# ScalarE sums and f stores reordered in the head, and stores issued behind the landed copies of a turn

### What does this kernel compute?

```python
x = x + _L0_conv_ref(_gn(x), ...)
x = x + _L1_conv_ref(_gn(x), ...)

# in _L0_conv_ref, on the normalized image:
f = relu(einsum('nchw,oc->nohw', x, cw) + conv_b)      # 256 -> 64 channels
g = relu(einsum('nc,oc->no', x.mean((2, 3)), cw) + conv_b)
# g gives each image and channel a 5x5 kernel and a dilated 3x3 kernel,
# with a term that is the mean over all 16 images
y1 = lax.conv_general_dilated(fr, Wd, ...)             # depthwise, 5x5
y2 = lax.conv_general_dilated(fr, W2, ..., rhs_dilation=(2, 2))
out = einsum('nchw,oc->nohw', concatenate([y1, y2], 1), fuse_w) + fuse_b
```

### What does the change do?

Three edits. ScalarE does the first sums of the third batch before the first `store_f`, the other sums of that batch before the second, and all sums of the fourth batch before the third, which is no longer split into two halves. TensorE no longer divides `f_pair(2)` around `groups(2)`, nor `f_half(1)` around the product with `spread`: each runs whole, `f_pair(2)` ahead of `groups(2)` and `f_half(1)` behind the product. The queue, in turns 2 to 13, waits until the three copies that it issued in this turn have landed before it issues the turn's stores of out.

```diff
--- before.py
+++ after.py
@@ -266,6 +266,8 @@
                     first = {0: 6, 1: 8, 2: 10, 3: 12, 5: 14}[n]
                     write_f(first)
                     write_f(first + 1)
+                if 2 <= n < N - 2:
+                    sp.wait_ge(s_cp[n % 2], 48 * (n // 2 + 2))
                 if n >= 2:
                     outer(n - 2)
                 if 6 <= n < 14:
@@ -422,7 +424,7 @@
                         act.wait_ge(s_xs, m - 1)
                     act.activation(junkl[m % 2], plane(n, c), func, scale=scale, accum_out=dst).then_inc(s_xs, 1)

-            def store_f(q, cols=(0, 1)):
+            def store_f(q):
                 k, p = q // 2, q % 2
                 act.wait_ge(s_fmm, q + 1)
                 act.wait_ge(s_fbias, 2 * (k + 1))
@@ -431,11 +433,10 @@
                 bias = fbias[:, 2 * (k % 2) + p:2 * (k % 2) + p + 1]
                 src = fbank[q][:, :].rearrange("p (a b u s) -> p b s a u", b=4, u=16, s=2)
                 dst = slots[q].rearrange("p (h s k w) -> p h s k w", h=4, s=2, w=PITCH)
-                for col in cols:
+                for col in range(2):
                     act.activation(dst[:, 2:4, col, 0:8, 1:17], src[:, 0:2, col], ACT.Relu, bias=bias)
                     ins = act.activation(dst[:, 0:2, col, 1:9, 1:17], src[:, 2:4, col], ACT.Relu, bias=bias)
-                if cols[-1]:
-                    ins.then_inc(s_fev, 1)
+                ins.then_inc(s_fev, 1)

             def store_half(i):
                 q, h = LATE[i]
@@ -495,17 +496,14 @@
                 x_sums(0, u)
             for u in range(3):
                 x_sums(1, u)
+            x_sums(2, 0)
             store_f(0)
-            x_sums(2, 0)
-            store_f(1)
             x_sums(2, 1)
             x_sums(2, 2)
-            x_sums(3, 0)
-            x_sums(3, 1)
-            store_f(2, (0,))
-            x_sums(3, 2)
-            x_sums(3, 3)
-            store_f(2, (1,))
+            store_f(1)
+            for u in range(4):
+                x_sums(3, u)
+            store_f(2)
             store_f(3)
             store_f(4)
             store_half(0)
@@ -813,36 +811,33 @@
             f_pair(0, (1,))
             f_pair(1)
             shifts(1)
-            f_pair(2, (0,))
+            f_pair(2)
             groups(2)
-            f_pair(2, (1,))
             f_pair(3)
             shifts(2)
             f_pair(4)
             groups(3)

-            def f_half(i, cs=(0, 1)):
+            def f_half(i):
                 q, h = LATE[i]
-                if cs[0] == 0:
-                    pe.wait_ge(s_wsc, q // 2 + 1)
-                    if i == 0:
-                        pe.wait_ge(s_fev, 3)
-                    elif i == 1:
-                        pe.wait_ge(s_fbias, 6)
-                    elif i == 2:
-                        pe.wait_ge(s_fev, 4)
-                    elif i == 3:
-                        pe.wait_ge(s_hev, 2)
-                    else:
-                        pe.wait_ge(s_hev, i)
-                        pe.wait_ge(s_at, 1)
-                for c in cs:
+                pe.wait_ge(s_wsc, q // 2 + 1)
+                if i == 0:
+                    pe.wait_ge(s_fev, 3)
+                elif i == 1:
+                    pe.wait_ge(s_fbias, 6)
+                elif i == 2:
+                    pe.wait_ge(s_fev, 4)
+                elif i == 3:
+                    pe.wait_ge(s_hev, 2)
+                else:
+                    pe.wait_ge(s_hev, i)
+                    pe.wait_ge(s_at, 1)
+                for c in range(NC2):
                     for m, parts in enumerate((LO, HI)):
                         mm = pe.matmul(late_bank[i][parts, :], wsc[q // 2 % 2][:, c, 2 * (q % 2) + m, :],
                                        plane(2 * q + m, c)[:, h * HALF:(h + 1) * HALF],
                                        start=(c == 0), stop=(c == NC2 - 1))
-                if cs[-1]:
-                    mm.then_inc(s_hmm, 1)
+                mm.then_inc(s_hmm, 1)

             def attention_matrix():
                 pe.wait_ge(s_attw, 32)
@@ -854,12 +849,11 @@
                 mm.then_inc(s_atm, 1)

             f_half(0)
-            f_half(1, (0,))
             pe.wait_ge(s_gmr, BATCHES)
             for c in range(NC2):
                 mm = pe.matmul(px[:, 64:64 + N + BATCH], cw[:, c, :], spread[:, c, :], start=(c == 0), stop=(c == NC2 - 1))
             mm.then_inc(s_gmm, 1)
-            f_half(1, (1,))
+            f_half(1)
             flat = reg[0:64, 4696:5208]
             pe.wait_ge(s_sx, 2)
             pe.matmul(px[0:KROWS, 0:64], sel, flat[:, 0:64], start=True, stop=True).then_inc(s_smm, 1)
```

### What does the profiler show before the change?

How to read it: one execution, slowest core, us unless ns; L and a number is a source line. 1 busy time by engine, 2 the same in 40 slices (tenths; PEclk the granted TensorE clock), 3 DMA queues, 4 the chain that set the end, 5 groups by cost and what they waited for, 6 DMA issues and landing times.

```text
span 181.1 us, 5835 instructions
## 1 busy us (share of the span) xinstructions
PE 138.3 (76%) x2396; PEld 75.2 (42%) x2396; DVE 141.9 (78%) x277; ACT 109.2 (60%) x224; POOL 93.1 (51%) x139
## 2 busy tenths in 40 slices
PE   0020178919999999999999779869999999997340
PEld 0020132303333556565466364534675466743330
DVE  0079898868726959679989978997999999999830
ACT  2478391999975671944955652752855586545620
POOL 8900363605023586135233859631799935587460
PEclk9999999996999999999999999999999999999955
DMA  4999999999589999999998989898579999686956
GB/s 151 409 410 409 411 409 408 412 410 397 146 265 246 290 255 271 247 290 271 281 283 267 292 288 293 301 297 274 171 259 351 374 371 383 213 310 227 356 211 232
DMA packets 29418, 54.97 MB, mean 303 GB/s; under 512 B 2384, under 2 KB 19536, under 8 KB 27856
## 3 DMA queue, kind: packets, MB, share of 16 engines
q1 hardware_dynamic: 28976, 54.14, 89.4%
q10 hardware_dynamic: 416, 0.46, 0.7%
HBM read 32.80 MB, written 21.79 MB: 301 GB/s over the span
## 4 chain that ended last, share of the span: by engine, by line
PE 37%; DVE 18%; issue 10%; ACT 2%; POOL 1%; DVEq 0%
PE pf L902 17%; PE pt L886 11%; DVE reg L710 5%; DVE reg L700 5%; DVE xs L715 4%; PE pt L841 3%; DVE bs L724 2%; PE px L927 1%; PE pf L841 1%; PE pt L852 1%; ACT junks L481 1%; POOL cw L402 1%; PE pf L936 1%; ACT junks L478 0%; DVE xs L192 0%
## 5 line engine op out<-in xcount | busy, mean ns | idle before, releaser
L902 PE MATMUL pf<-reg,cst 128*128 128x512 f32 x128 | 59.4, 606 | 2.4 <-issue 1.3
L481 ACT ACTIVATE junks<-xs,sm 128x1024 bf16<-128x1024 f32 x31 | 35.5, 1148 | 21.9 <-DVE xs L715 21.7
L715 DVE SCALAR_TENSOR_TENSOR xs<-pf,cst,xs 128x1024 f32<-128x1024 f32 x31 | 38.4, 1265 | 2.8 <-PE pf L902 2.7
L902 PEld LDWEIGHTS pf<-reg,cst 128*128 128x128 f32 x128 | 22.9, 189 | 30.0 <-issue 29.7
L423 ACT ACTIVATE wa<-xs 128x1024 bf16<-128x1024 f32 x28 | 29.3, 1066 | 9.2 <-DMA xs<-x_dram 9.2
L334 POOL TENSOR_TENSOR pre<-cst,sv 128x512 f32<-128x512 f32 x15 | 15.9, 1062 | 19.7 <-ACT reg L458 10.5
L192 POOL TENSOR_TENSOR xs<-xs,sm 128x128 f32<-128x128 f32 x58 | 21.4, 403 | 8.3 <-ACT sm L465 8.3
L700 DVE STREAM_TRANSPOSE reg<-pt 128x1024 f32<-128x1024 f32 x16 | 19.9, 1243 | 6.2 <-PE pt L886 5.9
L560 DVE BATCH_NORM_STATS2 sm<-xs 128x6 f32<-128x512 f32 x36 | 22.5, 682 | 0.3
L724 DVE TENSOR_REDUCE bs<-xs 128x9 f32<-128x576 f32 x32 | 22.5, 746 | 0.0
L303 POOL TENSOR_TENSOR sm<-sm 128x8 f32<-128x8 f32 x4 | 6.6, 1639 | 27.8 <-DVE sm L587 27.8
(11 more groups left out here) (110 smaller groups left out, 143.7 us busy)
## 6 DMA issues: line engine op xcount, KB each, us to landing
xs<-x_dram SPq DMA_DIRECT2D x15, 1024.0 KB, 18.9
fc<-fd SPq DMA_DIRECT2D x48, 306.0 KB, 4.7
out_dram<-xs SPq DMA_DIRECT2D x32, 256.0 KB, 4.7
out_dram<-xs SPq DMA_DIRECT2D x16, 512.0 KB, 3.6
fd<-own SPq DMA_DIRECT2D x20, 153.0 KB, 5.5
fd<-reg SPq DMA_DIRECT2D x12, 153.0 KB, 6.9
xs<-x_dram SPq DMA_DIRECT2D x2, 512.0 KB, 17.3
cst<-columns_dram ACTq DMA_DIRECT2D x1, 319.0 KB, 5.1
```

The source lines that it names most:

```text
L481: act.activation(junk[m % 2], plane(n, c), ACT.Square, bias=nwb[:, c:c + 1], accum_out=accq[:, 1, m:m + 1]).then_inc(s_sq, 1)
L715: dve.scalar_tensor_tensor(out=plane(n, c), in0=pf[c][:, :], scalar=fb[:, c:c + 1], in1=plane(n, c), op0=ALU.add, op1=ALU.add, accum_out=r ...
L902: mm = pe.matmul(pf[c][:, h * HALF:(h + 1) * HALF], fw[:, 128 * c:128 * (c + 1)], y2[n % 2][:, h * HALF:(h + 1) * HALF], start=True, stop= ...
```

### How fast was the old version?

| what | value |
|---|---|
| median of 3 runs (range) | 183.85 us (182.86 to 184.98) |
| the profiled execution's own time | 183.04 us |
| its span in the profile | 181.1 us |
| VectorE busy | 141.9 us (78%) |
| TensorE matmuls busy | 138.3 us (76%) |
| ScalarE busy | 109.2 us (60%) |
| GpSimd busy | 93.1 us (51%) |
| DMA, mean over the span | 303 GB/s, 54.97 MB |
| copies of f, 48 issues of 306 KB | 4.7 us from issue to landing (median) |
| stores of out, 32 issues of 256 KB | 4.7 us (median) |
| stores of out, 16 issues of 512 KB | 3.6 us (median) |

### Faster or slower?

Run time went up by 5.0%.

The changed kernel takes 193.66 us (median of 4 runs, 192.09 to 197.65), the kernel before 184.41 us beside it (4 runs). The ratio is 1.0495, with a 95% interval of 1.0425 to 1.0565: slower by 5%.

The account below looks back on a forecast made before the run. A four-engine chain was taken to bound the kernel up to the first taps, then TensorE to about 100 us, then VectorE. About 3.9 us gained before the taps and about nothing in the turns gave 180.3 us, range 177.3 to 184.0.

Parts of the forecast that it names:

- the head: Before the first taps: sums moved into ScalarE's idle 3.87 us bring first taps from 59.79 to about 55.9; gain about 3.9 us.
- the turns: Twelve turns whose store issues wait for the copies' landing: about nothing expected, some of the early gain lost to late f writes.
- landing and the store issues (1.7 us) just fit: Sync queue: copies issued 6.5 us apart leave room for landing, 4.7 us at the median, and the store issues.
- Copies have nearly two turns before they are needed: Copies of f in the turns: this slack was given beside the expectation of about nothing there.
- The way to slower that was named: Queue falls behind in twelve turns, late copies, TensorE waits 0.6 us each: 7 us against 3.9, about 187 us; slower 0.13.
- An earlier start moves everything with it: After the first taps: waits stay on TensorE to about 100 us, then VectorE, so the 3.9 us gain carries through.

### Why was the prediction wrong?

The forecast was 180.3 us, a gain of about 3.9 us in the head and about nothing in the turns. The kernel became 5% slower, because of one line: the sync queue's wait for its own landed copies ahead of each turn's stores.

**The main cause.** The copies are the reads that bring an image's f back into SBUF, and its taps, TensorE's matmuls of the convolutions, can't start without them. The queue issues in order. With the wait, the issue of the copies (2.4 to 3.1 us in turns 7 to 12), the landing of the last one (4.4 to 5.7 us), the issue of the stores (1.4 us) and the next copies follow each other without overlap: 8.5 us a turn in the profiled execution, where the kernel before takes 6.3. The wait added alone to the kernel before gives 196.73 us, ratio 1.051 (1.034 to 1.068); the change with the wait taken out gives 182.44 us, ratio 0.987 (0.9785 to 0.9955). That it is the wait for the landing, not stores that meet the next copies, is shown by holding the stores until the taps of the following image are done: they go out 1.5 us ahead of the next copies, as with the wait, and the kernel takes 182.34 us, ratio 0.980. The Trainium skill's page "DMA: Bandwidth & Descriptors", section "Anatomy of one DMA — SWDGE (gpsimd) path", says that a semaphore wait happens on the issuing sequencer before dispatch, while the DMA engines only consume their queues. The section describes DMAs that GpSimd issues; the trace agrees for the sync queue, with 39.1 us of its time spent in this wait.

**The step that failed: "landing and the store issues (1.7 us) just fit".** It set the landing of the copies and the issue of the stores, 4.7 + 1.7 = 6.4 us, against the 6.5 us between two sets of copies in the profile before. The loop has a third part, the issue of the copies themselves, 1.73 us in turns 7 and 8 of the trace before. With it the sum is 8.1 us, 1.6 us over a turn, and it could have been made from that trace. Measured were 8.5 us, with the issue at 2.4 to 3.1 us.

**"Copies have nearly two turns before they are needed".** True, but such a reserve is spent once. Images up to 8 were tapped no later than before (112.01 against 112.77 us); then the reserve was gone and each turn took 2.1 us longer, seven times, 15.0 us in the profiled execution.

**The way to slower that was named** was the right mechanism (the queue falls behind, TensorE waits for copies) with a wrong size: 0.6 us in each of twelve turns, 7 us. It was 2.1 us in each of the last seven turns of the profiled execution. The chance of a slower kernel was put at 0.13, on a sum that left out the issue of the copies.

**The head** was right in mechanism and too large in size. Its sums filled ScalarE's hole, and the wait of VectorE for the third batch went. But the first taps moved by 2.76 us, from 59.79 to 57.03, not by 3.9: TensorE's product of the last batch's group sums was expected near 47.8 us and came at 48.95. The sum went by ScalarE alone and left out VectorE's own statistics: in the trace before, VectorE's copy of the sums at 49.60, which this product needs, had waited only 0.79 us for ScalarE, so VectorE by itself could have made it at 48.8, not at 47.5. After the change it came at 48.72, behind VectorE's last statistics, which had waited until 46.55 for the last image. With the wait taken out the head gains about 2.4 us (182.44 us, 1.3%).

**"An earlier start moves everything with it"** did not hold. Of the lead of 2.76 us at the first taps 0.76 us was left at image 2, before the wait could act; TensorE had stopped for 1.65 us among the taps of image 1. With the wait taken out the first taps came 1.57 us earlier, at 58.22, and image 2's came later than before, after a stop of 1.97 us. So it isn't shown that the 2.4 us are the earlier start. Nor does the chain of waits before leave TensorE at about 100 us, as the prediction has it; in the trace it stays there to 123.3 us, stops of TensorE included.

**Bytes.** The prediction did not think of them: the bytes of the stores lengthen the loop. With the wait kept and the stores of twelve turns cut to 8 of 128 partitions, the copies landed in 3.9 us at the median instead of 4.5, and the last copy of turn 7 in 3.4 us instead of 5.7; the stores were issued in 0.97 us instead of 1.43; the loop took 6.2 to 7.2 us, and the kernel 182.64 us. That stores right ahead of copies hold these up more than stores elsewhere is not shown: the median landing was 4.7 us before, 4.5 with the wait and 5.2 with the wait taken out. So the copies landed hardly sooner for the wait.

### What carries over to other kernels?

A wait for a transfer's landing in the queue that issued it turned the queue here into a loop of issue + landing + whatever it issues next. Add all three, the issue too, and hold the sum against the turn of the slowest engine; where it was longer here, two buffers hid it for some turns and then every turn paid. If stores are to go out behind the issue of loads, let the queue wait for something that the next loads need anyway (here the taps that free their buffer): the stores went out right ahead of the next loads, at no cost that could be measured, and with no gain either (182.34 us against 182.44 without any wait).

### What did the hardware show that was not expected?

TensorE's clock fell in some turns behind late copies. In stretches of taps after a wait, the windows of the changed kernel show (us from the start, length, busy time of TensorE's matmuls, of its weight loads, of VectorE, ScalarE and GpSimd; then the granted clock, DMA share, GB/s):

```profile
121.00:124.60 3.60, 3.54 (x129) 3.35 (x130) 0.00 (x0) 0.84 (x2) 0.49 (x2) 0.55 0.77 263
129.60:131.80 2.20, 2.13 (x129) 1.94 (x130) 1.35 (x3) 2.20 (x6) 2.04 (x5) 1.00 0.58 192
138.20:141.80 3.60, 3.57 (x129) 3.37 (x130) 0.01 (x1) 1.72 (x4) 3.52 (x7) 0.57 0.78 263
```

Taps that followed waits of 3.13 and 2.11 us ran at a clock of 0.55 and 0.57, near the lower level of 1.2 GHz, and took 3.4 to 3.5 us; those after a wait of 1.37 us ran at 1.00, the level of 2.4 GHz, and took 2.03 us. The length of the wait alone doesn't decide it: with the wait added to the kernel before, taps after 2.53 us took 2.03 us and taps after 1.39 us took 3.13.

```profile
163.61 2.03 PE L888 MATMUL pt<-fc,wa 64*32 64x128 f32 x128 [2.53 <-DMA fc<-fd]
...
171.46 3.13 PE L888 MATMUL pt<-fc,reg 64*32 64x128 f32 x128 [1.39 <-DMA fc<-fd]
```

In four of the last seven images of the changed kernel the taps took the longer time, 1.2 to 1.5 us more each. Yet this cost little: from 80.8 to 171.3 us the chain of waits runs through the queue and the landings alone, and of these taps only those of image 15 lie on it (3.19 us against 2.03).

TensorE also stops without a wait that the profile names. In the kernel before the taps of images 7, 8 and 9 broke off after 111, 102 and 93 recorded matmuls, for 1.03, 0.60 and 1.55 us; with the 8 fusing matmuls between, that is one stop every 127. With the wait taken out there were two, of 1.97 us and of 2.87 us, the second here:

```profile
103.79 3.70 PE L894 MATMUL pf<-reg,cst 128*128 128x512 f32 x8 [2.87 <-issue]
```

The page of the profile counts 19 packets with 0.31 MB in a queue of kind "instruction". The Trainium skill's page "Runtime: NRT & Kernel Launch", section "Instruction fetch mechanics", says that an engine's instructions are refilled in blocks of 256; 127 matmuls with a weight load each are 254, which is close to that. That late blocks cause these stops was not tried and stays open; nor is it known why they are in one run and not in another. In five of the eight kernels, with the old head and with the new, TensorE stopped at the same place, after 73 recorded taps of image 1.
